# A linear-attention stage with edge sums, second norms and the second divisor at other places of its order

### Which function is being tuned?

```python
def _L0_mix_ref(x, Wq, ...):                  # x: 6250 nodes x 256, 8 heads
    q_phi = _phi(q); k_phi = _phi(k)          # _phi(x) = x + 1 where x > 0, else exp(x)
    kv = jnp.einsum('blhd,blhe->bhde', k_phi, v)
    k_sum = k_phi.sum(axis=1)
    z = 1.0 / (jnp.einsum('blhd,bhd->blh', q_phi, k_sum) + 1e-06)
    out = jnp.einsum('blhd,bhde,blh->blhe', q_phi, kv, z)
    out = out.reshape(Bq, Lq, D_MODEL) @ Wo + bo
    x = _layernorm(x + out, ln1_g, ln1_b)
    ff = jax.nn.relu(x @ W1 + b1) @ W2 + b2
    x = _layernorm(x + ff, ln2_g, ln2_b)
    return x

# graph branch: 106250 edges, sums by target node
agg = jax.ops.segment_sum(x[src], dst, num_segments=N)
```

### What does the change do?

The plan has the same steps in another order. The seven `E` stand at nearly even distances (before, two stood close together among the queries, and three around `den1`, `w13` and `residual0`). `norm20` and `norm21`, which are ScalarE's work alone, move from before `w10` to behind `w11` and behind `den1`. `den1` moves behind `w12`. In the opening, the first two one-hot matrices are made before the first query features instead of between the two divisions, and the edge sum 3 goes behind the transposes. No operation is added or taken away.

```diff
--- before.py
+++ after.py
@@ -638,9 +638,9 @@
 
 
 def mix_order(ns, next_ns, first=False, last=False):
-    plan = """q0 E ln20 qphi0 q1 E ln21 norm20 norm21 qphi1 w10 den0 wlow0 divide0 w11 den1 E wlow1 w12 wlow2 divide1 w13 E wlow3
-              bias0 w14 wlow4 residual0 E w15 wlow5 residual1 w16 wlow6 w17 wo0 wlow7 wo1 E wo_sum0 wo_sum1 ln10 ln11 w20
-              norm10 norm11 w21 E t0 w2_sum0 tlow0 w22 t1 w23 w2_sum1 tlow1"""
+    plan = """q0 ln20 qphi0 q1 E ln21 qphi1 w10 den0 wlow0 divide0 w11 E wlow1 norm20 w12 den1 wlow2 divide1 norm21 w13 E wlow3
+              bias0 w14 wlow4 residual0 w15 E wlow5 residual1 w16 wlow6 w17 E wo0 wlow7 wo1 wo_sum0 wo_sum1 ln10 ln11 w20 E
+              norm10 norm11 w21 t0 w2_sum0 tlow0 w22 E t1 w23 w2_sum1 tlow1"""
     of_last = ("ln2", "norm2")
     of_next = ("q", "qphi", "den", "divide", "bias", "wo", "wo_sum", "ln1", "norm1", "t", "tlow")
     beyond = (("residual", 1), ("w2", 2), ("w2", 3), ("w2_sum", 1)) if ns < GS else ()
@@ -965,6 +965,8 @@
             dve.wait_ge(state_in, 64)
             for h in range(K2):
                 nc.vector.tensor_scalar(qdiv[:, h, :], headm[:], mom[:, h, D:D + 1], None, ALU.mult).then_inc(qdiv_ready, 1)
+            for t in range(LEAD):
+                edges.one_hot(dve, t)
             queries(0, 0)
             dve.wait_ge(momT_ps, 1)
             nc.vector.tensor_copy(momT, psX[:].rearrange("p k n -> p (k n)").rearrange("p (c h n) -> p c h n", c=K2, h=K2)
@@ -974,8 +976,6 @@
             for h in range(K2):
                 nc.vector.tensor_tensor(kvmT[:, h, :], psN[:, 1, 0, h * P:(h + 1) * P], headm[:], ALU.mult).then_inc(kvmT_saved, 1)
             divide(0, 0)
-            for t in range(LEAD):
-                edges.one_hot(dve, t)
             divide(0, 1)
             dve.wait_ge(rows_in, 16)
             nc.vector.tensor_tensor(rows[:, R_LN1B, :], rows[:, R_LN1B, :], rows[:, R_B2, :], ALU.add).then_inc(rows_ready, 1)
@@ -1112,10 +1112,10 @@
             pe.wait_ge(kvwo_saved, 1)
             for p in range(NP):
                 attention_out(0, p)
-            for t in range(2, MIX_PRO):
-                edges.sum_rows(pe, psG, t)
+            edges.sum_rows(pe, psG, 2)
             for p in range(NP):
                 transposes(0, p)
+            edges.sum_rows(pe, psG, 3)
             pe.wait_ge(w2_low, 1)
             for g in range(GROUPS + 1):
                 ns, n = width(g) // SUB, width(g)
```

### What did one profiled run look like?

One profiled execution on the slowest core, in us unless ns is written; L12 is line 12 of the kernel. 1 busy time (PEld: TensorE's weight loads), 2 busy tenths in 40 slices (PEclk: granted clock), 3 DMA queues, 4 the chain that ended last, 5 costly groups with the idle time before them and its releaser, 6 DMA issues. The chain is left out here.

```text
span 1851.0 us, 30388 instructions
## 1 busy us (share of the span) xinstructions
PE 1588.9 (86%) x10606; PEld 1318.3 (71%) x10606; DVE 1162.0 (63%) x2830; ACT 717.0 (39%) x1343; POOL 1111.1 (60%) x1088
## 2 busy tenths in 40 slices
PE   3668688888888888449999999999999975999996
PEld 2556477777677777437888888888888874888885
DVE  5866777777777777333444544444544354999998
ACT  3546444444444445233222232222232333444553
POOL 3655777666666666617777667766766002566663
PEclk8889899999999999769999999999999996999998
DMA  5566555444444443353554544544444102011111
GB/s 194 187 225 223 155 144 158 127 126 129 130 125 126 129 122 94 108 193 103 157 150 138 150 117 149 154 136 139 143 122 141 45 29 79 23 46 46 46 46 48
DMA packets 129810, 226.91 MB, mean 123 GB/s; under 512 B 16041, under 2 KB 93839, under 8 KB 129423
## 3 DMA queue, kind: packets, MB, share of 16 engines
q0 software_dynamic: 53664, 134.71, 25.2%
q1 hardware_dynamic: 76015, 90.49, 15.0%
HBM read 179.82 MB, written 45.32 MB: 122 GB/s over the span
## 5 line engine op out<-in xcount | busy, mean ns | idle before, releaser
L588 POOL DMA_INDIRECT ring<-table_dram,src_t x832 | 830.5, 998 | 359.9 <-issue 234.9
L1617 PE MATMUL psF<-h_split,w_ih 128*128 128x500 f32 (+1 forms) x1872 | 432.4, 385 | 2.0 <-DVE h_split L1493 2.0
L1617 PEld LDWEIGHTS psF<-h_split,w_ih 128*128 128x128 f32 x1872 | 336.1, 188 | 62.8 <-DVE h_split L1493 2.5
L1861 POOL TENSOR_TENSOR hg_split<-hg,hg_split 128x500 fp32r<-128x500 f32 (+1 forms) x104 | 146.1, 1414 | 117.5 <-ACT hg_split L1889 117.3
L614 PEld LDWEIGHTS psG<-oh,ring 128*128 128x128 f16 x3328 | 103.1, 97 | 156.7 <-issue 140.0
L614 PE MATMUL psG<-oh,ring 128*128 128x40 f16 x3328 | 120.4, 182 | 102.5 <-issue 45.3
L1137 PE MATMUL psF<-x_split,w 128*128 128x500 f32 (+1 forms) x624 | 186.8, 455 | 1.9 <-ACT ff_split L857 1.9
L1974 PE MATMUL psF<-z_split,e 128*128 128x500 f32 (+1 forms) x624 | 148.9, 385 | 16.7 <-DVE z_split L1904 16.7
L1137 PEld LDWEIGHTS psF<-x_split,w 128*128 128x128 f32 x624 | 135.1, 230 | 31.5 <-issue 7.7
L1152 PE MATMUL psN<-w,ff_split 128*125 128x256 f32 x1200 | 150.8, 283 | 2.5 <-DVE ff_split L1017 1.3
L1152 PEld LDWEIGHTS psN<-w,ff_split 128*125 128x125 f32 x1200 | 144.1, 186 | 2.8 <-DVE ff_split L1017 1.4
(11 more groups left out here) (196 smaller groups left out, 2761.9 us busy)
## 6 DMA issues: line engine op xcount, KB each, us to landing
ring<-table_dram,src_t POOLq DMA_INDIRECT x832
xs_dram<-xs_stage SPq DMA_DIRECT2D x12, 1024.0 KB, 5.1
xs<-xs_dram POOLq DMA_DIRECT2D x12, 1000.0 KB, 5.9
g_xs<-xs_dram POOLq DMA_DIRECT2D x12, 1000.0 KB, 10.8
xin<-in_x SPq DMA_DIRECT2D x7, 896.0 KB, 7.6
xng<-xn_dram SPq DMA_DIRECT2D x12, 500.0 KB
s_dram<-rows_sum SPq DMA_DIRECT2D x12, 500.0 KB
s1g<-s_dram SPq DMA_DIRECT2D x12, 500.0 KB
```

The costliest lines, as they stand in the source:

```text
L588: pool.indirect_dma_start(out=self.ring[:, t % RING, c, :], out_offset=None, in_=self.table[:, :], in_offset=bass.IndirectOffsetOnAxis(ap= ...
L1617: last = nc.tensor.matmul(psF[:, pos % F, 0:n], w_ih[:, wp, k, x * DH + m * P:x * DH + (m + 1) * P], h_s[:, xp, k, 0:n], start=(k == 0 and ...
L1861: pool.tensor_tensor(h_s[:, 1, m, 0:n], hx[:, m % 2, 0:n], h_s[:, 0, m, 0:n].bitcast(F32), ALU.subtract).then_inc(h_low, 1)
```

### What were the times without the change?

| | us |
|---|---|
| median of 3 runs | 1855.66 (1853.18 to 1861.83) |
| profiled execution, its own time | 1852.97 |
| its span in the profile | 1851.0 |
| TensorE busy | 1588.9 (86%) |
| VectorE busy | 1162.0 (63%) |
| GpSimd busy | 1111.1 (60%) |
| ScalarE busy | 717.0 (39%) |

### Did it help?

The kernel now needs 2.6% less time.

The changed kernel takes 1809.01 us (median of 4 runs, 1805.47 to 1811.35), the kernel before 1856.58 us beside it: 47.6 us less, a ratio of 0.974 with a 95% interval of 0.9711 to 0.9768. The forecast was 1822 us. In the profiled execution (1808.89 us by its own time) the span is 1806.8 us.

The account below looks back on a forecast made before the run. TensorE was taken to bound the attention stage: (29.3 + 4) x 12/11, about 36 us, put at 34 us net, gave 1822 us, 8 times in 10 between 1802 and 1843.

Parts of the forecast that it names:

- The first wait: At each group's second divisor, TensorE waits until ScalarE reads the first feed-forward product; removing it gains 29.3 us, 2.66 per group.
- The number of groups: In the attention stage, the window holds 11 of about 12 groups with these waits, so gains are multiplied by 12/11.
- The waits at edge sums: TensorE's waits for adds behind VectorE's second division, 42.0 us in all; most stays, a tenth goes, some 4 us.
- the 2 us that the prediction kept back: In front of the second feed-forward product, some freed time may reappear as waits for VectorE's low parts; net put at 34 us.
- The opening: One-hot matrices move into an idle stretch of VectorE; the first edge sum's 3.24 us wait is mostly covered, gain under 1 us.

### Why was the prediction right, and its size too small?

**The main cause.** The larger part of the 47.6 us comes from ScalarE's second norms, which no longer stand in front of its reading of the first feed-forward product. TensorE's second divisor needed the PSUM buffer of that product and waited 2.69 us per group on average, 26.9 us in ten groups of the stage; after the change this divisor waits for ScalarE not at all. Moving these norms alone in the old order gave 34.6 us (1857.81 to 1823.21 us), and putting them alone back in the new order took 27.5 us away again (1809.01 to 1836.53 us). The even distances of the edge sums, alone, gave 17.5 us.

**The first wait: right.** The prediction took off 2.66 us per group for the wait at the second divisor, all of it. It was 2.69, and all of it went.

**The number of groups: one too many.** The prediction took its window to hold 11 of about 12 groups with these waits and multiplied its sum by 12/11. The wait at the second divisor occurs in eleven groups only, and the window held them all. The second norms that run in a group belong to the group before it, so the first group has none, and its second divisor, in the kernel before the change, has no wait beside it:

```profile
220.43 1.00 PE L1061 MATMUL psF<-qphi,qdiv 128*128 128x500 f32 x2
```

So the sum by its own terms was some 33 us and not 36, a slip of under 3 us that the larger gain hides.

**The waits at edge sums: the two effects were named, their sizes were not.** The prediction said that two feed-forward products between neighbouring edge sums instead of one would shorten these waits, that TensorE's earlier arrival would lengthen them, and took off a tenth. They fell from 38.2 to 36.7 us in ten groups, a 25th. Each effect was larger than that: the distances alone cut them to 29.1 us, the norms alone raised them to 44.4. That they nearly cancel was not worked out, so the closeness of this term is partly luck. In the timeline nearly all of the wait that is left stands behind VectorE's two divisions of a group, whose reciprocals take 3.27 us each before and after; no run shortened them.

**The term that was missing: TensorE's clock.** The sum counted waits only. They fell by 2.95 us per group, where the prediction had 33.3 / 11 = 3.03; but the group became 4.28 us shorter. The other 1.33 us are work that ran at the higher clock: the granted clock over ten groups rose from 0.93 to 0.96, and the time at the lower level fell from 65 to 31 us. As an estimate, these 34 us at half the clock hold at most 17 us that the full clock gives back; 13.3 us came. The higher clock is not that of one execution: over the whole kernel it was 0.943 to 0.946 in the four runs of the changed kernel and 0.930 to 0.935 in seven runs of the kernel before. In the kernel before, a wait of 2.56 us was followed by two windows of 2 us with a granted clock of 0.60 and 0.54 and TensorE busy throughout, and two feed-forward products took 4.53 us in such a stretch instead of 2.96. So some idle stretches were paid for again after they had ended. The Trainium skill, in "TensorE: Matmul & The Clock Gate", section "HAM oscillation — how this bites in real kernels", describes a kernel in which a wait for data in each turn of a loop lowers the array's clock each time. The trace agrees for the wait just named, with 1.00 ahead of it, but not for every wait: behind one of 3.39 us in the changed kernel the granted clock stayed at 1.00. That the clock by itself moves the time was shown with useless products put into the two waits of the old order: the clock over ten groups rose to 0.99 and the kernel became 17.8 us faster (1857.81 to 1840.02 us), with more work and the same order on every engine.

As an estimate, 4.28 us in each of eleven groups is 47 us, about the 47.6 us measured; 1.33 x 11 = 14.6 us of it is the clock, about what lay between the 34 us of the forecast and the result. The rest of the account is small: the 2 us that the prediction kept back for waits at the second feed-forward product were not needed (0.5 us in ten groups).

**The opening: no gain shown.** Under 1 us of gain was expected. The first edge sum's wait became shorter, 2.46 us instead of 3.24, and changed its cause, from the one-hot matrices to a gather. The way to the first feed-forward product took 38.0 us before and 39.1 after, but kernels that do the same up to there differ as much, 38.0 to 39.2 us with the old opening and 37.9 to 39.1 with the new one, so neither a gain nor a loss is shown.

**What stays open.** The later second divisor and the opening were not run by themselves. With the norms put back, the wait for ScalarE came back at the third feed-forward product instead of the divisor, 2.3 us per group, so the later divisor does not remove it. Norms alone and distances alone multiply to 0.9735 and the whole is 0.974, which leaves the two nothing to explain if the parts do not influence each other. They do to some degree, as the norms' 34.6 us in the old order and 27.5 in the new one say, so that a gain or loss of a few us by the two is not excluded.

### What carries over to other kernels?

Where engines walk one common order, look at each wait for the step ahead of its releaser on the releaser's own queue: a long step that nobody needs yet, in front of a short read that frees a buffer, is worth moving even by two places. When such waits of TensorE are counted, look also at the granted clock behind each of them: here 2.95 us of removed waits per group came with 1.33 us more from work that no longer ran at half the clock. And a step moved off one engine's path makes that engine arrive earlier at the next wait, so price that wait anew, not as it stood: with the norms alone moved, the waits at edge sums rose from 38.2 to 44.4 us in ten groups.

### What was not expected of the hardware?

Useless products made this kernel faster: 30 of them per group, 3.9 us of TensorE time, in waits that were there anyway, raised the granted clock over ten groups from 0.93 to 0.99 and took 17.8 us off the whole. And the length of a wait alone did not tell whether the clock fell behind it. Behind the wait of 2.09 us that ended at 514.46 in the changed kernel the next windows show 0.50 and 0.72 (TensorE busy throughout), where the windows ahead of the wait show 1.00 (window, length, TensorE busy, granted clock, DMA share, GB/s):

```profile
511.00:513.00 2.00, 1.36 (x7) 1.00 0.46 146
513.00:515.00 2.00, 0.54 (x17) 0.93 0.64 202
515.00:517.00 2.00, 2.00 (x8) 0.50 0.53 176
517.00:519.00 2.00, 2.00 (x8) 0.72 0.41 93
```

Behind a longer wait of the same kernel, 3.39 us at the same edge sum of the group before, it stayed at 1.00. Why the two differ stays open.

```profile
475.52 0.55 PE L614 MATMUL psG<-oh,ring 128*128 128x40 f16 x16 [3.39 <-issue]
475.00:477.00 2.00, 1.48 (x21) 1.00 0.54 179
477.00:479.00 2.00, 1.89 (x9) 1.00 0.82 195
```
